# Last stage of a two-layer graph network: target rows rescaled on GpSimd, two bias matmuls a block dropped

## What was changed

Before, two matmuls a block put the last bias less the base into `pM` ahead of the last product, and VectorE multiplied each of four target tiles by its roots and added `pM` in one instruction a tile. Now `K.shift` holds the last bias less the base in every partition. GpSimd, in step k after issuing the next gathers of target rows, multiplies each tile of block k by its roots in place and adds `K.shift` to the whole block. The two matmuls are gone, and VectorE adds the block to `pM` in one instruction. The preparation of the bias rows in the first stage loses its second row.

```diff
         def bias_rows():
-            dve.memset(K.ones[:].bitcast(F32), 1.0)
+            dve.tensor_tensor(out=K.shift[:], in0=b3[:], in1=K.base[:], op=ALU.subtract)
...
+            def rescale(k):
+
+                pool.wait_ge(xd_full[k % 2], rows_in(k))
+                for j in range(tiles(k)):
+                    row = xd[:, k % 2, j]
+                    last = pool.tensor_scalar(out=row[:, 0:F], in0=row[:, 0:F], scalar1=row[:, F:F + 1], scalar2=None, op0=ALU.mult)
+                last.then_inc(xd_scaled, 1)
+                pool.wait_ge(xd_scaled, k + 1)
+                some = xd[:, k % 2, 0:tiles(k), 0:F]
+                pool.tensor_tensor(out=some, in0=some, in1=K.shift[:].rearrange("p (j f) -> p j f", j=1).to_broadcast([P, tiles(k), F]),
+                                   op=ALU.add).then_inc(xd_ready, 1)
...
                 if real(k + 1):
                     fetch_dst(k + 1)
+                if real(k):
+                    rescale(k)
                 for n in now[1:]:
                     pick_src(n)
...
             def mlp3(k):
...
-                for two in range(tiles(k) // 2):
-                    pe.matmul(pM[:, two * 2 * F:(two + 1) * 2 * F].rearrange("p (j f) -> p j f", j=2), K.ones[:],
-                              K.rows[:, 1].rearrange("p (a f) -> p a f", a=1).to_broadcast([P, 2, F]), start=True, stop=False)
                 for j in range(tiles(k)):
                     cols = slice(j * P, (j + 1) * P)
-                    last = mm3(pe, pY[:, j], (m2p[0][:, cols], m2p[1][:, cols]), (w3(K.wl_h), w3(K.wl_l)), False, j % 2 == 1)
+                    last = mm3(pe, pY[:, j], (m2p[0][:, cols], m2p[1][:, cols]), (w3(K.wl_h), w3(K.wl_l)), True, True)
...
-                    dve.wait_ge(xd_full[(k - 1) % 2], rows_in(k - 1))
+                    dve.wait_ge(xd_ready, k)
...
-                    for j in range(tiles(k - 1)):
-                        row = xd[:, (k - 1) % 2, j]
-                        last = dve.scalar_tensor_tensor(out=u[:, j], in0=row[:, 0:F], scalar=row[:, F:F + 1], in1=pY[:, j],
-                                                        op0=ALU.mult, op1=ALU.add)
-                    last.then_inc(u_done, 1)
+                    some = slice(0, tiles(k - 1))
+                    dve.tensor_tensor(out=u[:, some], in0=xd[:, (k - 1) % 2, some, 0:F], in1=pY[:, some],
+                                      op=ALU.add).then_inc(u_done, 1)
```

More of the change, by code:

```diff
@@ L144, in edges0 @@
     raw_m = spare[:, 1024:1024 + (NBLK - M1) * P].rearrange("p (n o) -> p n o", o=P)
-    rows, rows_h, rows_l = (spare[0:4, 2048 + n * 2 * F:2048 + (n + 1) * 2 * F].rearrange("p (n f) -> p n f", n=2)
-                            for n in range(3))
+    rows, rows_h, rows_l = (spare[0:4, 2048 + n * F:2048 + (n + 1) * F] for n in range(3))
     keep_h, keep_l = sb("keep_h", [4, 1]), sb("keep_l", [4, 1])
@@ L167, in edges0 @@
     b3, base_st, base_mv = small[:, 7 * P:9 * P], sb("base_st", [P, 6]), sb("base_mv", [P, 2])
-    base4, b4, minus_even = sb("base4", [P, C, 4]), sb("b4", [P, C, 4]), sb("minus_even", [4, 1])
+    base4, b4 = sb("base4", [P, C, 4]), sb("b4", [P, C, 4])
     pT, pU, pS = K.pT, K.pU, K.pS
@@ L482, in bias_rows @@
             then(dve.tensor_scalar(out=even[:], in0=odd[:], scalar1=-1.0, scalar2=1.0, op0=ALU.mult, op1=ALU.add))
-            then(dve.tensor_scalar(out=minus_even[:], in0=even[:], scalar1=-1.0, scalar2=None, op0=ALU.mult))
-            then(dve.scalar_tensor_tensor(out=rows[:, 1], in0=K.base[0:4], scalar=minus_even[:, 0:1], in1=rows[:, 1],
-                                          op0=ALU.mult, op1=ALU.add))
             for r, mark in ((0, even), (1, odd)):
-                then(dve.scalar_tensor_tensor(out=rows[:, 0], in0=pS[0:4, r], scalar=mark[:, 0:1],
-                                              in1=rows[:, 0], op0=ALU.mult, op1=ALU.add))
+                then(dve.scalar_tensor_tensor(out=rows, in0=pS[0:4, r], scalar=mark[:, 0:1], in1=rows,
+                                              op0=ALU.mult, op1=ALU.add))
             then(dve.tensor_copy(rows_h.bitcast(F32R), rows))
@@ L491, in bias_rows @@
             then(dve.tensor_scalar(out=rows_l, in0=rows_l, scalar1=keep_l[:, 0:1], scalar2=None, op0=ALU.mult))
-            for n in range(2):
-                last = dve.scalar_tensor_tensor(out=K.rows[0:4, n], in0=rows_h[:, n], scalar=keep_h[:, 0:1],
-                                                in1=rows_l[:, n], op0=ALU.mult, op1=ALU.add)
+            last = dve.scalar_tensor_tensor(out=K.rows[0:4], in0=rows_h, scalar=keep_h[:, 0:1], in1=rows_l, op0=ALU.mult, op1=ALU.add)
             last.then_inc(side_ready, 1)
@@ L1112, in edges1 @@
         picked, moved_out = ([sem(f"{n}{b}") for b in range(2)] for n in ("picked", "moved_out"))
-        scaled, pads_clear = sem("scaled"), sem("pads_clear")
+        scaled, pads_clear, xd_scaled, xd_ready = sem("scaled"), sem("pads_clear"), sem("xd_scaled"), sem("xd_ready")
         has_full, marks = [sem(f"has_full{b}") for b in range(3)], sem("marks")
@@ L1308, in second_layer @@
                 for oc in range(C):
-                    pe.matmul(pL[:, oc, wide(k)], K.rows[:, 0, oc * P:(oc + 1) * P], has_k[:, k % 2, wide(k)], start=True, stop=False)
+                    pe.matmul(pL[:, oc, wide(k)], K.rows[:, oc * P:(oc + 1) * P], has_k[:, k % 2, wide(k)], start=True, stop=False)
                     for r in range(2):
@@ L1581, in __init__ @@
         self.w0_h, self.w0_l = sb("w0_h", [P, 3, C, F], F32R), sb("w0_l", [P, 3, C, F], F32R)
-        self.rows, self.ones = sb("rows", [P, 2, F], F32R), sb("ones", [P, P], F32R)
+        self.rows, self.shift = sb("rows", [P, F], F32R), sb("shift", [P, F])
         self.src, self.dst_gather = sb("src", [P, S.TC], I32), sb("dst_gather", [P, S.TC], I32)
@@ L1709, in laid_out @@
         "wt": np.stack(wt, 1), "cols": np.concatenate(cols, 1),
-        "rows": np.stack([np.concatenate([i["L1_gnn_b_rel"]] * 2, 0),
-                          np.stack([i["L1_gnn_b3"], np.zeros(F, np.float32)] * 2)], 1),
+        "rows": np.concatenate([i["L1_gnn_b_rel"]] * 2, 0),
         "rel_r": edges_to(i["edge_type_2"], 0).reshape(S.TC, P),
```

## The computation

```python
x = layernorm(x + L0(x, edge_index, edge_attr, bases, ...))   # dense over all 50000 nodes
# L1, on the same edges:
S = x[src]
msgs = relu(relu(S @ W_rel[r].T + b_rel[r]) @ W_rel[r].T + b_rel[r])     # r = relation of the edge, 2 of them
agg = segment_sum(msgs, dst, n_nodes)
i, f, g, o = split(agg @ W_ih.T + b_ih + b_hh, 4)
hn = sigmoid(o) * tanh(sigmoid(i) * tanh(g))
y = relu(relu(hn @ W1.T + b1) @ W2.T + b2) @ W3.T + b3
x = layernorm(x + y)
```

## Baseline

| what | value |
|---|---|
| median of 3 runs | 2100.64 us (2099.05 to 2106.18) |
| profiled execution, its time | 2094.42 us |
| its span in the trace | 2092.6 us |
| busy over the span: TensorE (PE) / VectorE (DVE) / ScalarE (ACT) / GpSimd (POOL) | 86% / 76% / 62% / 52% |
| 1500 to 1600 us: PE / DVE / ACT / POOL busy | 96.39 / 68.78 / 56.93 / 76.64 us |
| 1800 to 1900 us: PE / DVE / ACT / POOL busy | 100.00 / 76.41 / 63.07 / 50.22 us |
| granted TensorE clock, 1500 to 1600 and 1800 to 1900 us | 0.98 and 1.00 of full speed |
| GpSimd's share of the chain that ended last | 4% |

### Its profile

One profiled execution on the slowest core, in us unless ns is written; L12 is line 12 of the kernel. 1 busy time (PEld: TensorE's weight loads), 2 busy tenths in 40 slices (PEclk: granted clock), 3 DMA queues, 4 the chain that ended last, 5 costly groups with the idle time before them and its releaser, 6 DMA issues. The chain is left out here.

```text
span 2092.6 us, 27510 instructions
## 1 busy us (share of the span) xinstructions
PE 1808.9 (86%) x8746; PEld 1407.5 (67%) x8746; DVE 1580.1 (76%) x2284; ACT 1299.3 (62%) x1818; POOL 1084.0 (52%) x1200
## 2 busy tenths in 40 slices
PE   4676589999988899997999999925999999999994
PEld 3565478888866566765666666614787788888883
DVE  4787556666678789997999999942777677777773
ACT  2333346666648788885888888822566566666663
POOL 7555556667508800002555555565477665555443
PEclk9899899999999999999999999967999999999997
DMA  9999999999979999997999999945355322222210
GB/s 351 385 334 380 359 363 342 339 339 332 346 238 260 338 354 336 336 333 305 381 389 385 391 385 388 357 153 149 98 154 162 103 74 68 68 71 70 66 40 27
DMA packets 194034, 541.44 MB, mean 259 GB/s; under 512 B 27013, under 2 KB 77291, under 8 KB 193506
## 3 DMA queue, kind: packets, MB, share of 16 engines
q1 hardware_dynamic: 136354, 414.87, 54.2%
q0 software_dynamic: 47136, 73.62, 15.0%
q10 hardware_dynamic: 10400, 51.20, 6.4%
HBM read 341.49 MB, written 253.66 MB: 284 GB/s over the span
## 5 line engine op out<-in xcount | busy, mean ns | idle before, releaser
L605 POOL DMA_INDIRECT scratch_y<-sums,k_target x196 | 318.2, 1623 | 161.2 <-issue 70.4
L986 ACT ACTIVATE d_o<-d_u,d_free 128x256 f32<-128x256 f32 x392 | 203.2, 589 | 65.1 <-POOL d_free L1023 64.9
L959 PE MATMUL d_pN<-d_y,d_free 128*128 128x512 f32 x392 | 193.2, 615 | 44.4 <-DVE d_u L1049 34.0
L964 PEld LDWEIGHTS d_pN<-k_ident,d_r 128*128 128x128 f32 x1568 | 190.7, 192 | 47.4 <-issue 46.9
L57 PE MATMUL pU<-d_part_h,k_w_h 128*128 128x512 f32 x392 | 165.4, 422 | 36.2 <-DVE d_part_l L849 16.8
L964 PE MATMUL d_pN<-k_ident,d_r 128*128 128x128 f32 x1568 | 190.9, 275 | 0.0
L784 ACT ACTIVATE d_part_h<-pT 128x1024 fp32r<-128x1024 f32 x98 | 100.5, 1026 | 144.5 <-PE pT L756 112.7
L837 DVE TENSOR_TENSOR d_part_l<-pT,d_part_h 128x1024 fp32r<-128x1024 f32 x98 | 119.9, 1224 | 85.3 <-ACT d_part_h L784 77.1
L57 PE MATMUL pS<-d_part_h,k_w_h 128*128 128x512 f32 x392 | 164.9, 421 | 16.5 <-ACT d_h L806 10.4
L1020 POOL TENSOR_TENSOR d_free<-d_free,k_minus_half 128x8 f32<-128x8 f32 (+1 forms) x100 | 163.7, 1637 | 0.2
L1049 DVE SCALAR_TENSOR_TENSOR d_u<-d_pN,d_free,k_base 128x256 f32<-128x256 f32 x392 | 161.0, 474 | 0.0
(11 more groups left out here) (214 smaller groups left out, 4936.2 us busy)
## 6 DMA issues: line engine op xcount, KB each, us to landing
scratch_h<-d_h SPq DMA_DIRECT2D x192, 512.0 KB
out<-d_o SPq DMA_DIRECT2D x97, 520.0 KB, 5.9
k_ring<-scratch_y SPq DMA_DIRECT2D x98, 512.0 KB
d_h<-scratch_h SPq DMA_DIRECT2D x98, 512.0 KB, 7.0
d_y<-scratch_y SPq DMA_DIRECT2D x98, 512.0 KB, 7.8
scratch_y<-in_x ACTq DMA_DIRECT2D x25, 2000.0 KB
k_ring<-scratch_h SPq DMA_DIRECT2D x94, 512.0 KB
attr<-in_attr_t SPq DMA_DIRECT2D x25, 512.0 KB
```

What stands on the lines that cost most here:

```text
L605: pool.indirect_dma_start(out=A["y"], out_offset=bass.IndirectOffsetOnAxis(ap=K.target[:, t:t + 1], axis=0), in_=K.sums[:, t], in_offset=N ...
L959: pe.matmul(pN[k % 4][:, 2 * two:2 * two + 2].rearrange("p j f -> p (j f)"), twice[:], y[:, k % 4, two * 2 * F:(two + 1) * 2 * F], start=T ...
L964: last = pe.matmul(pN[k % 4][:, j, cc * P:(cc + 1) * P], r[:, k % 4, cc, j * P:(j + 1) * P], K.ident[:], start=False, stop=j % 2 == 1 and ...
L986: last = act.activation(o[:, k % 4, j, 0:F], u[:, k % 3, j], ACT.Identity, bias=nb[:, n, j:j + 1], scale=rs[:, n, J + j:J + j + 1])
```

## A guess before measuring

The prediction took GpSimd to bound the last stage's early blocks and TensorE its later ones. Early losses of 15 and 9 us less a 9 us saving gave +15 us: 2115 us, in a range of 2101 to 2129 us.

## Measured

Change in run time: +1.2%.

The changed kernel takes 2126.89 us (median of 10 runs, 2115.06 to 2135.49) against 2099.85 us for the kernel before on the same chip (10 runs): a ratio of 1.0125, 95% interval 1.0097 to 1.0153. The profiled executions spread further apart, 2125.7 against 2092.6 us of span, so the traces are compared stretch by stretch.

What follows compares the result with a forecast made beforehand.

Steps and rivals of the forecast that it cites:

- That GpSimd bounds the early steps and TensorE the late ones: Last stage: GpSimd, gathering three blocks of source rows a step, limits early blocks; TensorE, with matmuls back to back, later ones.
- GpSimd's new work at 5 us a block: Four multiplications of 128x256 and one addition of 128x1024 a block on GpSimd: 5 us, just under twice VectorE's 2.65 us.
- An early loss of 24 us, 15 in three steps without slack and 9 in three more: Last stage's early steps: new work added in full in three, 15 us; the next three pass on perhaps 9 us together.
- A saving of 9 us for the dropped bias pair: TensorE: 0.46 us removed in each of about 18 later blocks, some 8 us, plus about 1 us at the two ends.
- In later blocks this fits into GpSimd's idle half: Later blocks of the last stage: GpSimd's added work, taken as 5 us a block, fits into its idle time.

## Afterwards

### Why the prediction was right, and where its terms were off

**The main cause.** In the first nine steps of the last stage GpSimd's queue sets the length of a step, because it issues twelve gathers of source rows (later up to twelve stores) beside its other work, and the change adds about 7 us to that queue in every step. The kernel became 1.25% slower, 2126.89 against 2099.85 us. It is shown from both sides: the kernel before with the same five instructions added on a tile that nobody reads took 2136.69 us, and its first nine steps took 281.7 us against 239.9 before and 282.0 with the change; the changed kernel with this work done only from block 9 on took 2091.59 us, and its first nine steps 239.5 us.

**That GpSimd bounds the early steps and TensorE the late ones: right.** The prediction read it from GpSimd's first instruction after VectorE's statistics of a block, which started without idle time at three points, 27.7 and 26.8 us apart. After the change these steps last 34.6 us, again without idle time.

**GpSimd's new work at 5 us a block: too low.** It was 6.9 us in an early step (4.5 for four multiplications, 2.4 for the addition) and 7.4 us in a late one. The addition was near the guess of twice VectorE's time (2.59 against 1.225 us, 2.1 times). The multiplications were not: 1.18 us each against 0.36 us, 3.3 times. The single row of a multiplication on GpSimd, 128x128 in 1.39 us, had pointed that way and was set aside. The Trainium skill (GPSIMD Engine Reference, section 3.1) puts the addition at 1.96 times VectorE's time; this trace agrees in an early step (2.40 against 1.225 us) and has 2.1 times on average. The Trainium skill (GPSIMD Engine Reference, section 4.1) calls one-input work on GpSimd roughly line-rate; here the multiplication by a column took 3.3 times VectorE's time, and the measurement decides.

**An early loss of 24 us, 15 in three steps without slack and 9 in three more: too low.** It was 42.1 us from block 0 to block 9, nine steps and not six. The four steps from block 1 to 5 grew by 7.8 to 9.5 us each. Of the other five, two became shorter, by 5.3 and 2.3 us, and the three after or between them longer, by 2.6 to 9.8 us. In the kernel before, GpSimd had idled 3.67, 4.48 and 2.41 us ahead of that first instruction in the three steps from block 5 to 8, less than the 6.9 us that were added; after the change all three waits were gone.

**A saving of 9 us for the dropped bias pair: right by itself, and partly spent again.** With the pair gone and no new work on GpSimd the kernel took 2089.4 us, some 13 us less (5 to 20), and a late block 24.44 instead of 24.91 us. In the changed kernel a late block takes 24.59 us.

**"In later blocks this fits into GpSimd's idle half": the step that failed.** It fits into GpSimd's time and yet costs. While GpSimd adds, a two-input instruction of VectorE waits: a subtraction of 128x512 (`e_m2p_l`), 0.69 us before, takes 2.53 us when it starts inside the addition. The Trainium skill (Advanced Engine Details and Errata, GPSIMD Details under Miscellaneous Facts) says that GpSimd shares a read and a write interface with VectorE and conflicts with VectorE's instructions that have two SBUF inputs. The trace agrees for the addition, by 1.8 us for this subtraction. VectorE's next results come late, ScalarE reads the gates late, and TensorE loses 0.15 us a block. In the drain, the last steps, the step from block 22 to 23 takes 22.93 instead of 19.68 us, and 20.31 us with the pair gone and no new work on GpSimd. GpSimd's queue does not bound it, as GpSimd waits 4.67 us for VectorE at its end. The addition lengthens one subtraction of VectorE on the path from 0.69 to 1.44 us, and TensorE's granted clock is 0.78 of full speed over the step, so that matmuls of 512 columns start 0.43 us apart instead of 0.23 us. TensorE had stood idle for 2.2 us before its clock fell; in the kernel before it idled 2.1 us there and kept 1.00, so why the clock fell stays open.

The errors point the same way: the early loss was larger than forecast and the net saving smaller, so that 15 us were expected where some 27 us came. The direction and the engine were right by their reasons; the range, 2101 to 2129 us, held the time only near its upper end, by its width.

### What to carry to other kernels

Before moving work to an engine that is half idle on average, look for the stretch where its queue has no gap; there 6.9 us of new work made a step of this kernel 7.8 us longer, and as much work on which nothing depends cost the same stretch as much. With the same work left out of the first nine steps alone, the kernel took 2091.59 us, some 0.5% less than before. Price a moved instruction on the engine that will run it, one-input and two-input work apart, and see which instruction of VectorE a two-input instruction of GpSimd will meet.

### What the runs showed of the hardware that was not expected

- A multiplication of 128x256 by a column took GpSimd 1.18 us, more than three times VectorE's 0.36 us, while the addition of 128x1024 took 2.1 times VectorE's.
- GpSimd's two-input addition holds up VectorE's two-input instructions until it ends: a subtraction of 128x512 went from 0.69 to 2.53 us, a pair of scans from 2.46 to 4.56 us. Its multiplications did not do this: a subtraction of 128x512 (`e_aggp_l`) that began and ended while they ran, at 1869.06 us, took 0.68 us as before.
- Such a delay did not lengthen a late block while the bias pair was kept: with the extra work on GpSimd and the bias pair kept, a late block took 24.92 us, as without it (24.91), though the subtraction took 2.52 us there too.
- The first step, from block 0 to 1, took 30.6 us in the kernel before, with no new work, and with the work from block 9 on, and 25.3 to 26.3 us wherever GpSimd had new work in the early blocks; which wait makes it so stays open.
